# Feed-forward weights split during the context attention, left keys' evictions spread over the query stage, low-part products issued last

## The diff under test

1. The feed-forward weights are split once. `attend_context` takes 33 pieces (11 chunks of gate, up and down weights, 128 x 512 each), five in each batch: SP loads a piece to `f_raw`, GpSimd copies it to `f_hi` and subtracts, SP stores both parts to DRAM (`f_hi`, `f_lo`) and waits for both stores before it loads the next piece. `load_weights` in the two late halves then loads ready high and low parts, four chunks ahead; `round_weights`, `split_weights` and `reload_weights` are gone from ScalarE, GpSimd and SP. The first loads are released when the scores of the half's last batch are done. The loops over the batches on SP and GpSimd become unrolled.
2. The left keys and values are projected after query group 13 instead of 20. ScalarE rounds one piece of the seven after each of groups 14 to 20; VectorE subtracts them after groups 14, 21, 22 and 23. The value parts are stored after group 16, the key parts behind the last query store.
3. Where values, features or `h` are weighed, the two products with the high part of the late operand go first, and the wait for its low part stands before the third. In `down` all eight high-part matmuls go before the four low-part ones.

```diff
-LEFT_AT, LEFT_PIECES = NQ - 4, 1 + 2 * (KV - 1)
+LEFT_PIECES = 1 + 2 * (KV - 1)
+LEFT_AT, LEFT_HI_AT, LEFT_LO_AT = 13, range(14, 14 + LEFT_PIECES), (14, 21, 21, 22, 22, 23, 23)
...
-                    if i == LEFT_AT + 1:
-                        sp.wait_ge(left_lo, LEFT_PIECES)
-                        for of, to in ((vl_hi[:, :].bitcast(F32), "vl_hi"), (vl_lo[:, :].bitcast(F32), "vl_lo"),
-                                       (kl_hi.rearrange("d b h n -> d (b h n)"), "kl_hi"), (kl_lo.rearrange("d b h n -> d (b h n)"), "kl_lo")):
-                            sp.dma_start(io[to], of).then_inc(keep["left_stored"], 16)
+                    if i == LEFT_HI_AT[2]:
+                        sp.wait_ge(left_lo, 1)
+                        for of, to in ((vl_hi, "vl_hi"), (vl_lo, "vl_lo")):
+                            sp.dma_start(io[to], of[:, :].bitcast(F32)).then_inc(keep["left_stored"], 16)
+                sp.wait_ge(left_lo, LEFT_PIECES)
+                for of, to in ((kl_hi, "kl_hi"), (kl_lo, "kl_lo")):
+                    sp.dma_start(io[to], of.rearrange("d b h n -> d (b h n)")).then_inc(keep["left_stored"], 16)
...
+                def next_weights(n):
+                    if n:
+                        sp.wait_ge(f_split, 2 * n)
+                        (low, high), _, to = f_piece(n - 1)
+                        for at, of in zip(to, (high, low)):
+                            sp.dma_start(at, of).then_inc(f_stored, 16)
+                    if n < 3 * NFC:
+                        if n:
+                            sp.wait_ge(f_stored, 32 * n)
+                        (raw, _), of, _ = f_piece(n)
+                        sp.dma_start(raw, of).then_inc(f_in, 16)
...
+                def split_weights(b, i):
+                    n = W_PER_BATCH * b + i
+                    if n < 3 * NFC:
+                        (raw, high), _, _ = f_piece(n)
+                        pool.wait_ge(f_in, 16 * (n + 1))
+                        nc.gpsimd.tensor_copy(high.bitcast(F32R), raw).then_inc(f_split, 1)
+                        pool.wait_ge(f_split, 2 * n + 1)
+                        nc.gpsimd.tensor_tensor(raw.bitcast(F32R), raw, high, ALU.subtract).then_inc(f_split, 1)
...
-                with pool.Fori(1, B - 1) as b:
+                for b in range(1, B - 1):
                     batch(b, False)
...
-                    pe.wait_ge(p_lo_ready, STEPS * b + (g + 1))
+                    pe.wait_ge(p_hi_ready, STEPS * b + (g + 1))
...
+                    pe.matmul(out, v_hi[0:n, t, kv, :], high, start=t == 0, stop=False)
+                    pe.matmul(out, v_lo[0:n, t, kv, :], high, start=False, stop=False)
+                    pe.wait_ge(p_lo_ready, STEPS * b + (g + 1))
+                    pe.matmul(out, v_hi[0:n, t, kv, :], low, start=False, stop=False).then_inc(pv_done, 1)
...
-            if last and t >= NF - AHEAD_CHUNKS:
-                self.round_weights(act, NFC * (b // HB) + t - (NF - AHEAD_CHUNKS))
...
     def load_weights(self, sp, n):
-        (f0, rows), raw, ring = FC[n % NFC], self.raw(n), n % NFC % RAW_RING
+        f, ring = n % NFC, n % NFC % W_RING
+        if f >= W_RING:
+            sp.wait_ge(self.down_done, n - W_RING + 1)
+        for name, flat in zip(("f_hi", "f_lo"), self.flat_c):
+            of, to = self.io[name][f], self.weights(flat, n).bitcast(F32)
...
     def gate_up(self, pe, half, f):
-        pe.wait_ge(self.w_ready, 2 * i + 1)
+        pe.wait_ge(self.raw_in[f % W_RING], self.raw_count(i))
...
     def down(self, pe, half, f):
-        pe.wait_ge(self.w_ready, 2 * i + 2)
+        pe.wait_ge(self.h_hi_ready, i + 1)
+        for out, to in parts:
+            pe.matmul(out, hi[0:n, to], high, start=f == 0, stop=False)
+            pe.matmul(out, lo[0:n, to], high, start=False, stop=False)
         pe.wait_ge(self.h_lo_ready, i + 1)
+        for out, to in parts:
+            mm = pe.matmul(out, hi[0:n, to], low, start=False, stop=f == NFC - 1)
         mm.then_inc(self.down_done, 1)
...
-            sp.wait_ge(t.n_turned, NF * last)
-            for f in range(AHEAD_CHUNKS):
+            sp.wait_ge(t.scored, NSB * (last + 1))
+            for f in range(W_RING):
                 t.load_weights(sp, NFC * half + f)
-            for f in range(AHEAD_CHUNKS):
-                t.split_weights(pool, NFC * half + f)
```

More of the change, by code:

```diff
@@ L117 @@
 AHEAD = (6, 14)
+W_PER_BATCH = 5
 HY_RESIDUAL, HY_STATS, HY_RSTD, HY_NORM, HY_TURN, HY_COPY, HY_LOGITS, HY_MEAN, HY_YN, HY_RSTD2, HY_LOGIT_ROWS = (
@@ L450, in _ @@
                                                  ACT.Copy).then_inc(left_in, 1)
[L451 to L458, removed]
+                    if i in LEFT_HI_AT:
+                        piece = LEFT_HI_AT.index(i)
+                        act.wait_ge(left_done, 2 if piece else 1)
+                        if piece:
+                            of, to, _ = left_keys((piece - 1) // 2, (piece - 1) % 2)
+                            nc.scalar.activation(to.bitcast(F32R), of, ACT.Copy).then_inc(left_hi, 1)
+                        else:
+                            nc.scalar.activation(vl_hi[:, :], ps[0:B * LEFT, 6, 0:KV * HD], ACT.Copy).then_inc(left_hi, 1)
                     if i in WQ_HI_AT:
@@ L508, in _ @@
                         split_latents(range(B // 2, B))
[L509 to L516, removed]
+                    for piece in range(LEFT_PIECES):
+                        if LEFT_LO_AT[piece] == i and piece:
+                            of, hi, to = left_keys((piece - 1) // 2, (piece - 1) % 2)
+                            dve.wait_ge(left_hi, LEFT_PIECES)
+                            nc.vector.tensor_tensor(to.bitcast(F32R), of, hi, ALU.subtract).then_inc(left_lo, 1)
+                        elif LEFT_LO_AT[piece] == i:
+                            dve.wait_ge(left_hi, 1)
+                            nc.vector.tensor_tensor(vl_lo[:, :], ps[0:B * LEFT, 6, 0:KV * HD], vl_hi[:, :].bitcast(F32), ALU.subtract).then_inc(left_lo, 1)
                     if i in WQ_LO_AT:
@@ L624, in attend_context @@
         m_yn = in_home(T, STREAMS, SW)
+        f_raw, f_hi = in_home(128, D), in_home(128, D)
         m_y, h_res, mixer = in_home(T, SW), in_home(T, EARLY, 4, 4), sb("m_mixer", [T, 2])
@@ L667, in attend_context, with f_piece @@
         w1_in, small_in = keep["w1_in"], keep["small_in"]
+        f_in, f_split, f_stored = (sem("f_" + n) for n in ("in", "split", "stored"))
+        def f_piece(n):
+            c, kind = divmod(n, 3)
+            f0, rows = FC[c]
+            if kind == 2:
+                part = slice(CHUNK_IN, CHUNK_ALL)
+                return [t[0:rows, :] for t in (f_raw, f_hi)], io["wdT"][f0:f0 + rows, :], [io[w][c, 0:rows, part] for w in ("f_hi", "f_lo")]
+            part = slice(kind * NK * 128, (kind + 1) * NK * 128)
+            return ([t.rearrange("p (k n) -> p k n", k=NK)[:, :, 0:rows] for t in (f_raw, f_hi)],
+                    io[("wgT", "wuT")[kind]][:, :, f0:f0 + rows],
+                    [io[w][c, :, part].rearrange("p (k n) -> p k n", k=NK)[:, :, 0:rows] for w in ("f_hi", "f_lo")])
         w1_hi_ready, w1_lo_ready, bk_ready = (sem(n) for n in ("w1_hi", "w1_lo", "bk"))
@@ L743, in load_late_rows, with weights_at @@
                         sp.dma_start(rows2[i], io["x1_4"][i]).then_inc(rows_in, 16)
+                def next_weights(n):
[9 more added lines that the diff above has]
+                        sp.dma_start(raw, of).then_inc(f_in, 16)
+                def weights_at(b, i):
+                    if W_PER_BATCH * b + i <= 3 * NFC:
+                        next_weights(W_PER_BATCH * b + i)
                 def batch(b, first, last):
@@ L749, in batch @@
                     load_chunk(sp, io, keep, b, 3)
+                    weights_at(b, 0)
                     if not first:
@@ L752, in batch @@
                     load_chunk(sp, io, keep, b, 4)
+                    weights_at(b, 1)
                     if last:
@@ L758, in batch @@
                     load_chunk(sp, io, keep, b, NCH - 1)
+                    weights_at(b, 2)
                     if not first:
@@ L779, in batch @@
                         load_chunk(sp, io, keep, b + 1, 0)
+                        weights_at(b, 3)
                     if last:
@@ L792, in batch @@
                         load_chunk(sp, io, keep, b + 1, 1)
+                        weights_at(b, 4)
                     spread_recip(b, 0)
@@ L811, in _ @@
                 batch(0, True, False)
-                with sp.Fori(1, EARLY + 2) as b:
+                for b in range(1, EARLY + 2):
                     batch(b, False, False)
@@ L827, in _ @@
                 sp.wait_ge(stored, 48 * B + 64)
+                sp.wait_ge(f_stored, 32 * 3 * NFC)
             @block.gpsimd
@@ L866, in batch @@
                             split_chunk(nc, pool, keep, b, ROUND_AFTER[gi])
+                            if ROUND_AFTER[gi] >= 3:
+                                split_weights(b, ROUND_AFTER[gi] - 3)
```

(83 more changed lines are left out.)

## The program it belongs to

```python
x = x + tanh(g_xattn[0]) * L0_xattn(layernorm(x), ctx)   # 16 query heads, 4 key/value heads of 96; keys: 1444 context rows + 100 own rows
x = x + tanh(g_ffn[0])   * L0_ffn(layernorm(x))          # 4 streams mixed by a 50-step Sinkhorn matrix
x = x + tanh(g_xattn[1]) * L1_xattn(layernorm(x), ctx)   # one head of 512 over the 1444 features
x = x + tanh(g_ffn[1])   * L1_ffn(layernorm(x))          # the feed-forward part:
#   up, gate = x @ W_up.T, silu(x @ W_gate.T)            # 512 -> 1376
#   y = (gate * up) @ W_down.T                           # 1376 -> 512
```

## The kernel as it stood

| what | before |
|---|---|
| median of 3 runs | 1679.87 us |
| the profiled execution, its own time | 1678.78 us |
| its span in the trace | 1677.0 us |
| TensorE busy | 1546.4 us (92%) |
| VectorE busy | 1162.3 us (69%) |
| ScalarE busy | 850.4 us (51%) |
| GpSimd busy | 447.6 us (27%) |
| DMA | 135.67 MB, mean 81 GB/s |

### Profiler output for the unedited kernel

The page is one execution under the profiler, slowest core; times in us unless marked ns, Lnnn a source line. Parts: engine busy times, 40 slices in busy tenths (PEclk is TensorE's granted clock), DMA queues, the critical chain, the costliest instruction groups (busy, mean ns, idle before and its releaser), DMA issues. The chain is left out here.

```text
span 1677.0 us, 26480 instructions
## 1 busy us (share of the span) xinstructions
PE 1546.4 (92%) x9128; PEld 1398.4 (83%) x9128; DVE 1162.3 (69%) x2766; ACT 850.4 (51%) x1745; POOL 447.6 (27%) x618
## 2 busy tenths in 40 slices
PE   6969999999999999999999999999968787789798
PEld 5969889889989988988988998987856587767598
DVE  5458668668758767887887887867579869536612
ACT  3323844754663573484466466347456422346432
POOL 3241102102102101110210210573047444347352
PEclk9979999999999999999999999999989989899899
DMA  7656022022122112112202212231463171132240
GB/s 233 190 137 173 21 68 60 18 59 55 33 59 53 37 31 63 41 31 58 59 17 56 57 47 59 59 99 48 181 189 115 57 246 47 45 121 93 58 141 25
DMA packets 130844, 135.67 MB, mean 81 GB/s; under 512 B 47906, under 2 KB 108578, under 8 KB 129202
## 3 DMA queue, kind: packets, MB, share of 16 engines
q1 hardware_dynamic: 130562, 133.94, 27.8%
q10 hardware_dynamic: 144, 0.00, 0.0%
HBM read 108.76 MB, written 27.15 MB: 81 GB/s over the span
## 5 line engine op out<-in xcount | busy, mean ns | idle before, releaser
L169 POOL TENSOR_TENSOR keep_c_lo<-keep_home,keep_c_hi 128x256 fp32r<-128x256 f32 x192 | 137.5, 746 | 800.0 <-ACT keep_c_hi L929 534.2
L1133 DVE TENSOR_TENSOR a_p_lo<-a_ps,a_p_hi 128x400 fp32r<-128x400 f32 x384 | 219.1, 571 | 122.3 <-ACT a_p_hi L943 118.6
L1017 DVE TENSOR_REDUCE keep_home<-a_ps 100x2 f32<-100x512 f32 x392 | 254.0, 679 | 31.5 <-PE a_ps L1261 27.1
L943 ACT ACTIVATE a_p_hi<-a_ps 128x400 fp32r<-128x400 f32 (+1 forms) x416 | 209.8, 504 | 45.9 <-PE a_ps L33 8.2
L939 ACT ACTIVATE a_ps<-a_ps 128x400 f32<-128x400 f32 (+1 forms) x416 | 203.9, 490 | 54.7 <-PE a_ps L33 54.7
L893 ACT ACTIVATE a_k_hi<-a_ps 96x256 fp32r<-96x256 f32 (+1 forms) x288 | 109.0, 379 | 173.7 <-PE a_ps L33 170.2
L31 PE MATMUL a_ps<-keep_c_hi,keep_wkv 128*128 128x256 f32 x576 | 168.6, 293 | 14.2 <-PEq L347 14.2
L1261 PE MATMUL a_ps<-a_k_hi,keep_q_ring_hi 96*100 96x256 f32 (+1 forms) x896 | 168.0, 276 | 3.5 <-ACT a_k_hi L893 2.8
L1007 DVE TENSOR_TENSOR a_k_lo<-a_ps,a_k_hi 96x256 fp32r<-96x256 f32 (+1 forms) x288 | 121.3, 421 | 71.7 <-ACT a_k_hi L893 65.1
L32 PE MATMUL a_ps<-keep_c_lo,keep_wkv 128*128 128x256 f32 x576 | 164.3, 285 | 0.0
L33 PE MATMUL a_ps<-keep_c_hi,keep_wkv 128*128 128x256 f32 x576 | 163.9, 285 | 0.0
(11 more groups left out here) (299 smaller groups left out, 3676.7 us busy)
## 6 DMA issues: line engine op xcount, KB each, us to landing
keep_home<-in_ctxT SPq DMA_DIRECT2D x40, 512.0 KB, 4.1
keep_home<-in_ctxT SPq DMA_DIRECT2D x16, 1024.0 KB, 6.7
keep_home<-in_ctxT SPq DMA_DIRECT2D x8, 840.0 KB, 6.1
keep_home<-in_wgT SPq DMA_DIRECT2D x20, 256.0 KB, 3.4
keep_home<-in_wuT SPq DMA_DIRECT2D x20, 256.0 KB, 3.7
keep_home<-in_wdT SPq DMA_DIRECT2D x20, 256.0 KB, 4.8
keep_home<-recip_scratch SPq DMA_DIRECT2D x32, 150.0 KB, 2.6
q_hi_scratch<-keep_q_ring_hi SPq DMA_DIRECT2D x24, 150.0 KB, 2.0
```

Source lines behind the costliest of these rows:

```text
L169: last = nc.gpsimd.tensor_tensor(keep["c_lo"][:, slot, k, 0:n], keep["raw"][:, k, 0:n], keep["c_hi"][:, slot, k, 0:n].bitcast(F32), ALU.su ...
L943: nc.scalar.activation(p_hi[0:n, g % RING, :], bank, ACT.Copy).then_inc(p_hi_ready, 1)
L1017: nc.vector.tensor_reduce(maxima[:, heads[0]:heads[-1] + 1, at], ps[0:T, S0 + n % 3, 0:len(heads) * keys].rearrange("p (h k) -> p h k", h= ...
L1133: nc.vector.tensor_tensor(low[rows, s % RING, :], ps[rows, S0 + s % S_BANKS, 0:G * T], p_hi[rows, s % RING, :].bitcast(F32), ALU.subtract) ...
```

## Forecast, written ahead of the run

TensorE, busy 951.54 of 970 us in the attention, was taken to bound the kernel, with time to win only outside it. Terms of 6 + 6 + 1 + 6 - 1 = 18 us gave 1662 us, range 1648 to 1676.

## Timing with the edit

Change in run time: -1.4%.

The changed kernel took 1654.43 us (median of 4 runs, 1650.69 to 1662.49) against 1679.93 us (1679.24 to 1680.17). The ratio is 0.9856, with a 95% interval of 0.9828 to 0.9885: 1.4% faster. Its runs spread over 12 us, those of the kernel before over 1 us here, but over 9 us in 18 executions taken beside the experiments (1674.20 to 1682.95), next to two at a mean granted clock of 0.69 and 0.76 that took 2683 and 1918 us. The longest run of the changed kernel (1662.49 us) had the lowest mean granted clock (0.969), the shortest (1650.69 us) the highest (0.978).

A forecast was written before the change was run, and what follows sets the result against it.

The forecast's parts named there:

- The first feed-forward half: TensorE's 15.9 us wait for the low part of `h`: high-part products first and a shorter chain gain 6 us.
- The stage boundary: Gap of 14.2 us between query stage and attention: spreading the left keys shortens SP's queue of issues, gaining 6 us.
- The second feed-forward half: Second half of the late feed-forward: a gain of 1 us.
- The last batches of the late attentions: Last batch of each late attention: ScalarE no longer rounds three chunks, gaining 3 us in each half, 6 together.
- The attention: Context attention: SP's waits for 33 weight pieces and TensorE's extra wait at each weighing cost a net 1 us.
- The other side: Extra waits and GpSimd's new work disturb TensorE by 3% of 970 us, 29 us: about 1691 us; slower 0.12.

## Review

### Why the prediction was right

The prediction named 1662 us, 1648 to 1676, and faster with a chance of 0.80. The kernel took 1654.43 us instead of 1679.93 (ratio 0.9856, 0.9828 to 0.9885). The direction and the range held; the terms of the sum were off by more than the sum was.

**The main cause.** The first feed-forward half, from its first gate product to the first query product behind it, went from 104.8 to 86.4 us, 18.4 of the 26.4 us between the two profiled spans. GpSimd no longer subtracts there. VectorE was the engine that held TensorE up (its gate product came late, behind side work), and its products with two operands in SBUF ran slower beside GpSimd's subtractions: the 100x64 product of the Sinkhorn steps took 466 ns with them and 225 ns without, the mixing of streams 443 and 343 ns. With the weights split once alone, the half took 89.6 us and the product 225 ns. With 48 idle subtractions put back on GpSimd, which no chunk waits for, the half took 98.4 us and the kernel 1665.86 us: 12.0 of the 18.4 us are shown by this alone. The other 6.4 us are not separated; the two lengths came back only in part there (406 and 376 ns), and ScalarE's roundings stayed gone. Of the whole 18.4 us some 6 us are TensorE's own busy time (85.47 to 79.32 us), which fell as it waited less and was granted 0.96 of the full clock instead of 0.91. The Trainium skill says in "SBUF — State Buffer", section "Who interferes with whom", that a VectorE instruction with two SBUF inputs contends with a GpSimd instruction that reads SBUF, and that the port pair they share is an exclusive lock. The trace agrees: the product took 0.73 to 0.82 us instead of 0.22, so 0.5 to 0.6 us more, which is less than one GpSimd subtraction (0.73 us), and the reciprocal with one input stayed at 253 ns.

**The stage boundary: 6 us of 14.2 were forecast.** The mechanism was right in the main: SP's queue of stores held the meeting of the engines, and the left keys held that queue. But SP's wait of 5.8 us was not one for the left keys themselves. It ended with the low part of a query group that VectorE had to make after them, and three issues behind the left stores took 1.61 to 2.04 us instead of 0.43. So the gain was larger: TensorE's wait fell from 14.2 to 5.1 us, and the attention began 10.2 us earlier. With the left keys alone spread the kernel took 1673.02 us against 1679.08.

**The first feed-forward half: 6 us were forecast, 18.4 came.** This is the term that was mis-sized most. The prediction counted TensorE's 15.9 us of waits for the low part of `h` and gave the new order of products a share in the gain. With the order changed alone the half took 103.5 us, 1.3 us less than before: TensorE then waited 15.0 us for the high part. The prediction did mention that GpSimd's subtractions would go, but put a shorter chain down to it, not VectorE's own products at half the time, and so it took VectorE's busy time, 73.60 of 85.80 us in that stretch before and 59.01 of 70.30 us after, for fixed.

**The second feed-forward half: 1 us was forecast.** It went from 85.1 to 84.4 us. There VectorE has no side work (11.57 of 70 us busy), so GpSimd's 33.19 us had nothing to slow that TensorE waits for.

**The last batches of the late attentions: 3 us each were forecast.** In the first half of the second attention, the stretch from its first score product to the first gate product went from 119.0 to 116.5 us, and to 116.4 to 116.7 in each kernel without ScalarE's roundings. For the second half, from the queries to the gate products, the changed kernel went from 140.9 to 138.1 us and the others with split weights took 140.3 to 141.8 us. The gain is in all four of them even so, some 2.5 us: TensorE's wait for the normalised rows ahead of the gate products fell from 7.5 to 5.0 or 5.1 us, and the time in which it was not busy from 21.3 to 22.1 us in the three kernels that still round the weights to 19.0 to 19.7 us. What hides it is TensorE's own busy time there, 118.6 to 122.8 us for the same matmuls at a granted clock of 0.96 to 0.91.

**The attention: a net loss of 1 us was forecast.** A net loss of 7.1 us came, from the attention's first product to its last score product. The failed step is that weight pieces and the order of products would each do next to nothing. From the first score product against all queries to the last, the four kernels with low-part products last took 1010.3 to 1012.7 us and the three without 1016.6 to 1018.0 us: 6 us gained, more than the waits for low parts ahead of it (4.7 us in all). Only the first batch paid: from the attention's first product to its first score product against all queries it took 82.2 us instead of 68.8. SP waited from 150.96 to 165.15 us for the store of a weight piece, though the row maxima, which are issued behind it, had been ready from 152.88, and TensorE stood 10.6 us. The loss of 13.4 us is more than the whole gain at the stage boundary. With two weight pieces fewer in the first batch the wait fell to 3.7 us and this part to 76.2 us. Alone, the spread left keys cost it 4.0 us (the key store is now issued last, SP waits 6.5 us for its landing before it loads the queries, and TensorE 2.2 us for them) and the weight pieces 8.4 us.

**The other side**, TensorE disturbed by 3% through the whole attention, did not come: 33 pieces of GpSimd's work and one more wait at each weighing left it at least as full as before (247.70 of 250 us from 180 to 430 us, before 246.84).

**What stays open.** Why the runs of the changed kernel spread over 12 us. The mean granted clock was 0.969 in the longest and 0.978 in the shortest; what moves it was not found. Why the new order is worth 6 us in the attention: about half of it is TensorE busy for less time and half shorter gaps, but no run takes the order and the place of the wait apart. And why, with two pieces fewer in the first batch, the row maxima still held TensorE for 3.7 us there: transfers issued ahead of them were still landing, but no run moved those.

### What to carry to other kernels

Before you move work on GpSimd, look at VectorE's durations beside it and without it, instruction by instruction: where a product with two SBUF operands takes two lengths, VectorE's busy time is not fixed, and GpSimd's work off the critical path is on it all the same. Work that moves to an idle engine also goes through the queue that feeds it: a wait for a store in the queue of a DMA issuer holds back everything behind it, so put it where nothing urgent follows, and not into the batch that also loads the constants. When waits for one operand vanish after a reordering, look whether they came back as waits for another.

### What was not expected of the hardware

- A VectorE product of 100x64 with both operands in SBUF took 0.22 to 0.23 us alone and 0.73 to 0.82 us beside GpSimd subtractions of 128x256 (0.73 us each). Operations of 128x400 with one operand in PSUM were not slowed. In the kernel before they never met GpSimd's work, but beside the idle subtractions (one stretch of them from 1349.50 to 1353.72 us) eight of them took 0.56 to 0.58 us, against means of 0.576 and 0.566 us without GpSimd:

```profile
1349.99 0.58 DVE L2004 TENSOR_TENSOR t_ps<-t_ps,t_p 128x400 f32<-128x400 f32 x1 [7.66 <-ACT t_p L1984]
...
1351.63 0.56 DVE L2008 TENSOR_TENSOR t_n_lo<-t_ps,t_n_hi 128x400 fp32r<-128x400 f32 x1
```

- A DMA issue on SP that takes 0.43 us took up to 2.04 us when many stores were under way at the end of the query stage, and one took 4.59 us in batch 0 of the changed kernel.
- Three matmuls in the order high x high, low x high, high x low, with the wait for the late operand's low part ahead of the third, made the attention 6 us shorter than the order high x high, high x low, low x high with that wait ahead of all three. The waits for that low part differ by 1 us (4.7 against 3.7 us).
